# Reading finished sums over two neighbouring PSUM banks in one instruction

**Trace summary.** The page is one execution under the profiler, slowest core; times in us unless marked ns, Lnnn a source line. Parts: engine busy times, 40 slices in busy tenths (PEclk is TensorE's granted clock), DMA queues, the critical chain, the costliest instruction groups (busy, mean ns, idle before and its releaser), DMA issues. The chain is left out here.

```text
span 1978.6 us, 29323 instructions
## 1 busy us (share of the span) xinstructions
PE 1888.8 (95%) x8696; PEld 1545.9 (78%) x8696; DVE 1561.8 (79%) x2554; ACT 1038.2 (52%) x1805; POOL 670.2 (34%) x455
## 2 busy tenths in 40 slices
PE   6898899999999999999999999999999999999998
PEld 4776677877878888878888788878888788887887
DVE  7898898768676887888788797888878888887434
ACT  5565566656665456444564455544555445643331
POOL 4665665243221532226131352215322261223100
PEclk8899999999999999999999999999999999999999
DMA  3666877778798776786777777867767867768877
GB/s 137 242 227 236 287 267 245 250 267 283 259 306 292 248 254 209 254 275 203 257 248 242 260 215 243 268 229 247 248 203 263 277 212 249 233 235 272 271 264 257
DMA packets 173817, 491.55 MB, mean 248 GB/s; under 512 B 19794, under 2 KB 24018, under 8 KB 165330
## 3 DMA queue, kind: packets, MB, share of 16 engines
q1 hardware_dynamic: 173650, 489.52, 74.2%
HBM read 407.13 MB, written 82.31 MB: 247 GB/s over the span
## 5 line engine op out<-in xcount | busy, mean ns | idle before, releaser
L901 DVE TENSOR_TENSOR right<-raw,right 128x512 fp32r<-128x512 f32 x616 | 516.6, 844 | 319.4 <-ACT right L801 316.5
L1152 PE MATMUL main_ps<-right,left 128*128 128x512 f32 x1824 | 735.5, 403 | 17.3 <-DVE acc L983 11.5
L1154 PE MATMUL main_ps<-right,left 128*128 128x512 f32 x1824 | 717.1, 393 | 0.0
L1153 PE MATMUL main_ps<-right,left 128*128 128x512 f32 x1824 | 715.7, 392 | 0.0
L801 ACT CAST right<-raw 128x512 fp32r<-128x512 f32 x616 | 379.6, 620 | 509.6 <-PE main_ps L1154 308.7
L652 POOL TENSOR_TENSOR x_lo<-rows,x_hi 128x512 fp32r<-128x512 f32 x128 | 179.7, 1404 | 728.8 <-ACT x_hi L762 728.8
L1152 PEld LDWEIGHTS main_ps<-right,left 128*128 128x128 f32 x1824 | 344.8, 189 | 86.9 <-DVE acc L983 14.1
L1154 PEld LDWEIGHTS main_ps<-right,left 128*128 128x128 f32 x1824 | 344.4, 189 | 76.6
L1153 PEld LDWEIGHTS main_ps<-right,left 128*128 128x128 f32 x1824 | 345.9, 190 | 63.3
L657 POOL TENSOR_TENSOR rows<-rows,masked 128x512 f32<-128x512 f32 x128 | 195.0, 1523 | 366.4 <-DVE masked L936 366.4
L966 DVE STREAM_TRANSPOSE x1t<-rows 32x256 f32<-32x256 f32 x656 | 285.8, 436 | 10.6
(11 more groups left out here) (96 smaller groups left out, 2172.6 us busy)
## 6 DMA issues: line engine op xcount, KB each, us to landing
right<-right_kept SPq DMA_DIRECT2D x360, 512.0 KB, 5.0
raw<-w SPq DMA_DIRECT2D x320, 256.0 KB, 4.0
raw<-right_sums SPq DMA_DIRECT2D x256, 256.0 KB, 4.5
out<-acc SPq DMA_DIRECT2D x64, 512.0 KB, 7.9
rows<-x SPq DMA_DIRECT2D x31, 1024.0 KB, 7.3
right_kept<-right SPq DMA_DIRECT2D x60, 512.0 KB, 4.4
sums<-w SPq DMA_DIRECT2D x16, 1024.0 KB, 6.1
right_sums<-sums SPq DMA_DIRECT2D x16, 1024.0 KB, 5.5
```

The source lines that it names most:

```text
L901: return nc.vector.tensor_tensor(out_, whole, head.bitcast(F32), ALU.subtract)
L1152: nc.tensor.matmul(out_, left_hi, right_hi, start=start, stop=False, skip_group_check=resumed)
L1153: nc.tensor.matmul(out_, left_hi, right_lo, start=False, stop=False, skip_group_check=resumed)
L1154: return nc.tensor.matmul(out_, left_lo, right_hi, start=False, stop=stop, skip_group_check=resumed)
```

**Timings so far.**

- time, median of 3: 1981.01 us (1978.58 to 1983.89)
- profiled execution: 1980.44 us, span 1978.6 us
- TensorE matmuls: 1888.8 us busy, 95%
- VectorE: 1561.8 us busy, 79%
- ScalarE: 1038.2 us busy, 52%
- DMA: mean 248 GB/s

**Task.**

```python
# layer 0 (W, b picked by session; cmask and tmask by length)
h = gelu(einsum('bct,bch->bht', x * cmask, W) + b)
x = x + (einsum('bht,hs->bst', h, W2) + b2) * tmask
# layer 1
base = einsum('btd,od->bto', x, W)
weights = softmax(top_k(x @ Wr.T + bias, 2))
lora = einsum('bter,bte,eor->bto', einsum('btd,erd->bter', x, A), gates, B)
x = x + base + 2.0 * lora
```

**Change tried.** The four banks become one PSUM tensor, so that the two banks of a column half j are neighbours. One instruction of 2 x 512 columns reads both. It waits for the end of the whole tile (`w_used`), where the read of bank 0 used to wait for the tile's first three matmuls alone (`main_ready`, which goes away). The count of finished reads goes up once for both banks, so TensorE waits for the one read of both before it writes either of them. The matmuls and all other work stay as they are.

```diff
         rank_sums = nc.dram_tensor("rank_sums", (2, P, CHUNK), F32, kind="Internal").ap()
         right_kept = nc.dram_tensor("right_kept", (N // 2, P, 2, CHUNK), F32, kind="Internal").ap()
 
-        main_ps = [ctx.enter_context(nc.psum_tensor(f"main_ps{b}", [P, CHUNK], F32)) for b in range(GROUP)]
+        main_all = ctx.enter_context(nc.psum_tensor("main_all", [P, GROUP, CHUNK], F32))
+        main_ps = [main_all[:, b] for b in range(GROUP)]
         layer0_ps = [ctx.enter_context(nc.psum_tensor(f"layer0_ps{h}", [P, CHUNK], F32)) for h in range(HALVES)]
         side_ps = ctx.enter_context(nc.psum_tensor("side_ps", [P, CHUNK], F32))
 
...
             count = [sum(e[1] in engine for e in FIRST_ENDS), sum(e[1] in engine for e in ENDS)]
             return 0 if known(g, 0) else count[0] + count[1] * (g - 1)
 
-        def wait_bank(engine, g, i, t, j):
-            end = ends(g)[i][0]
-            if t == 0:
-                engine.wait_ge(main_ready, 2 * (ends_before(g, ("act", "ve")) + i) + j + 1)
-            else:
-                engine.wait_ge(w_used, tile_no(g, last_tile_of(g, end, j)) + 1)
-
-        def wait_evicted(engine, g, i, t, j):
+        def wait_banks(engine, g, i, j):
+
+            engine.wait_ge(w_used, tile_no(g, last_tile_of(g, ends(g)[i][0], j)) + 1)
+
+        def banks(j):
+            return main_all[:, 2 * j:2 * j + 2]
+
+        def wait_evicted(engine, g, i, j):
 
             who = ends(g)[i][1]
             mine = sum(e[1] == who for e in ends(g)[:i])
             engine.wait_ge(act_evicted if who == "act" else ve_evicted,
-                           4 * (ends_before(g, (who,)) + mine) + 2 * j + t + 1)
+                           2 * (ends_before(g, (who,)) + mine) + j + 1)
 
         def evictions_at(g, n, who):
 
...
 
             def evict(g, i, j):
                 _, _, name, _ = ends(g)[i]
-                for t in range(PAIR):
-                    wait_bank(sc, g, i, t, j)
-                    if j == 0 and t == 0 and not known(g, 0) and all(e[2] != name for e in ends(g)[:i]):
-                        sc.wait_ge(stored[name], PAIR * DMA * g)
-                    nc.scalar.copy(acc[:, area[name], t, j * CHUNK:(j + 1) * CHUNK], bank(t, j)[:]
-                                   ).then_inc(act_evicted, 1)
+                wait_banks(sc, g, i, j)
+                if j == 0 and not known(g, 0) and all(e[2] != name for e in ends(g)[:i]):
+                    sc.wait_ge(stored[name], PAIR * DMA * g)
+                nc.scalar.copy(acc[:, area[name], :, j * CHUNK:(j + 1) * CHUNK], banks(j)).then_inc(act_evicted, 1)
 
             def gated_heads(g, half):
                 sc.wait_ge(gated_turned, 2 * g + half + 1)
...
             def copy_turned(q):
                 ve.wait_ge(first_turned, q + 1)
                 c, t = q // CHUNKS, q % CHUNKS
-                nc.vector.tensor_copy(x1t[:, c, t * CHUNK:(t + 1) * CHUNK], main_ps[q % GROUP][:]
+                nc.vector.tensor_copy(x1t[:, c, t * CHUNK:(t + 1) * CHUNK], main_ps[q % GROUP]
                                       ).then_inc(first_copied, 1)
 
             def evict(g, i, j):
                 _, _, name, _ = ends(g)[i]
                 before = [e for e in range(i) if ends(g)[e][2] == name][-1]
-                for t in range(PAIR):
-                    wait_bank(ve, g, i, t, j)
-                    wait_evicted(ve, g, before, t, j)
-                    to = acc[:, area[name], t, j * CHUNK:(j + 1) * CHUNK]
-                    nc.vector.tensor_tensor(to, to, bank(t, j)[:], ALU.add).then_inc(ve_evicted, 1)
+                wait_banks(ve, g, i, j)
+                wait_evicted(ve, g, before, j)
+                to = acc[:, area[name], :, j * CHUNK:(j + 1) * CHUNK]
+                nc.vector.tensor_tensor(to, to, banks(j), ALU.add).then_inc(ve_evicted, 1)
 
             def keep_side(g, half):
 
...
                 resumed = any(begun <= last_tile_of(g, end, j) < n for end, *_ in ends(g))
                 for t in range(PAIR):
                     wait_read(g, n, t, j)
-                    last = product(bank(t, j)[:], *left_of(g, n, t), right[:, n % W_SLOTS, 0], right[:, n % W_SLOTS, 1],
+                    last = product(bank(t, j), *left_of(g, n, t), right[:, n % W_SLOTS, 0], right[:, n % W_SLOTS, 1],
                                    starts, is_end, resumed)
-                    if t == 0 and is_end:
-                        last.then_inc(main_ready, 1)
                 last.then_inc(w_used, 1)
 
             def wait_read(g, n, t, j):
...
                 if not mine:
                     if not known(g, 0):
                         before = 0 if known(g, 1) else 2
-                        wait_evicted(pe, g - 1, len(ends(before)) - 1, t, j)
+                        wait_evicted(pe, g - 1, len(ends(before)) - 1, j)
                     return
                 for i, (end, *_) in enumerate(ends(g)):
                     if last_tile_of(g, end, j) == mine[-1]:
-                        wait_evicted(pe, g, i, t, j)
+                        wait_evicted(pe, g, i, j)
 
             def turn_gated(g, half):
                 pe.wait_ge(gated_ready, 2 * g + half + 1)
```

More of the change, by code:

```diff
@@ L244, in build @@
         w_used = sem("w_used")
-        main_ready = sem("main_ready")
         act_evicted = sem("act_evicted")
@@ L543, in store @@
                                .rearrange("a s d -> (a s) d") for t in range(PAIR)]
-                wait_evicted(sp, g, i, 1, 1)
+                wait_evicted(sp, g, i, 1)
                 for t in range(PAIR):
```

**Predicted.** TensorE was taken to bound the kernel. Later release at eight group ends (4 us) plus later starts (1 to 3 us), less 1 to 3 us given back, made about +4 us: 1985 us, range 1977 to 1995.

**After the run.** About level: a run takes 0.21% more time than it did.

The changed kernel took 1985.08 us (1979.58 to 1990.17, 20 runs) beside 1980.46 us for the kernel before (1976.67 to 1983.89, 20 runs): a ratio of 1.0021, 95% interval 1.0013 to 1.0029. It is slower by about 0.2%, that is 4 us. How much of the 4 us is there each time stays loose.

What follows compares the result with a forecast made beforehand.

Steps and rivals of the forecast that it cites:

- That the first bank would be given back 0.53 us later, and TensorE would pay it: At a group's end, TensorE waits until the merged add has read the second half too: 1.21 instead of 0.68 us.
- That eight group ends would cost 0.45 us each, 4 us in all: At each group's end only the last wait's delay stays, some 0.45 us; eight groups give 4 us.
- That places where VectorE is prompt would add 1 to 3 us: Where VectorE is prompt, the add starts later, waiting for the whole tile, with one other tile between: another 1 to 3 us.
- That 19.0 us of TensorE's waits were for VectorE's add: At group ends, TensorE stands still until VectorE's add onto acc frees a bank: 19.0 us in 11 waits.
- That shorter waits for act_lo and VectorE's saving would give back 1 to 3 us: VectorE's saving (5 us, only partly counting) and TensorE's shorter waits for act_lo afterwards give back 1 to 3 us.
- That the merged add would take 1.21 us: On VectorE, a merged add takes about 0.68 + 0.53 = 1.21 us, taking 74 x 0.07, or 5 us, from VectorE.
- That ScalarE's side does not matter: ScalarE's 128 copies of 589 ns become 64; ScalarE has room, and its saving is off the path.
- The size: Whole kernel: about +4 us, 1985 us; chances: slower by over 0.3% 0.35, within 0.3% 0.52, faster 0.13.

**Why the prediction was right in its sum and wrong in where the time goes.**

The prediction said +4 us, 1985 us, most likely within 0.3%; the first measurement gave 1985.08 us beside 1980.46, the second 1982.19 beside 1981.64. **The main cause of the time lost is the later release of the first PSUM bank after VectorE's merged add at the low-rank ends: in the traces it costs about 3 us from group 2 to the end.** From the add's start to TensorE's next matmul it was 0.73 us with one add for each bank and is 1.27 us with one add for both, and TensorE stands there waiting. That the sum came to the measured 4 us is in part luck: its main term was not where the time went, and the places that did cost made up for it. The whole times do not show the cause as the traces do (see the last point).

- *That the first bank would be given back 0.53 us later, and TensorE would pay it.* Right. At tile 84, the first after the low-rank tiles of a group's middle, the changed kernel falls back by 0.47 us in each of groups 2 to 6, in both of its traces. With nothing merged, and TensorE made to wait for the second bank's read, it is 0.59 us each time. With the adds at these ends back to one for each bank it is -0.06, and the stretch from group 2 to the end goes from +3.3 us over the kernel before to +0.3, on the same chip and with all other reads merged.
- *That eight group ends would cost 0.45 us each, 4 us in all.* This step failed, and it carried the sum (8 x 0.45 is in fact 3.6). At four ends, from group 2 to group 6, TensorE jumps back to the start of its loop, 3.3 to 4.1 us by the jump's record, and idles until it is over: 9.85 us in all before, 3.89 after. The later matmuls went into that idle time, and over these four ends the kernel fell back by nothing on the whole (+0.03, -0.09, -0.31 and +0.25 us). Past the end of group 6, where no jump follows, it lost 1.3 us. So did all five kernels traced with the bank given back late (the changed kernel twice and three variants), and none of the five with it given back early. Of the changed kernel's 1.3 us, 0.52 came by the later release, and most of the rest because after the longer stop TensorE's matmuls followed each other at 0.43 us instead of 0.23. The granted clock was 0.67 from 1788 to 1791 us where it was 1.00 before. In the last group the kernel fell back by only 0.17 us at the same tile, and what the first two group ends cost stays open.
- *That places where VectorE is prompt would add 1 to 3 us.* Mis-sized and misnamed. The place that costs most over the kernel is tile 84 (5 x 0.47 = 2.35 us in groups 2 to 6), and VectorE is late there, not prompt: the low-rank tile was finished more than a microsecond before the add began. It is late because it stands idle for an operand that ScalarE casts (1.56 us in group 3), and not because it is busy. Waiting for the whole tile, alone, took 1981.46 us (ratio 1.0002) and made no step there in groups 2 to 6. It made one of 0.48 us in the last group only: there ScalarE's later reads reach VectorE through that operand, while in the groups before a wait of ScalarE for layer 0 takes the delay up (1.21 us for 1.69).
- *That 19.0 us of TensorE's waits were for VectorE's add.* Misread. 9.85 of them are the four gaps of the loop jump, which the view puts down to VectorE's add as the last semaphore that came. The same sum of waits fell to 17.6 us while the kernel grew slower.
- *That shorter waits for act_lo and VectorE's saving would give back 1 to 3 us.* Not shown. The waits for act_lo fell from 39.1 to 35.9 us, but from 210 us on, where they fell from 28.6 to 25.0, they were 23.5 with nothing merged and the bank given back late. From 630 us on they hardly changed (5.1 and 4.8).
- *That the merged add would take 1.21 us.* Right: 1211 ns. VectorE's busy time on the adds fell by 6.0 us, for which 5 were forecast. The Trainium skill, in "VectorE: DVE Perf Modes", section on the TRN2 errata, puts the fixed part of a VectorE instruction that reads PSUM at 120 cycles of 0.96 GHz, so by that page merging two would save 0.125 us (estimate). Here two neighbouring adds took 1.28 us together against 1.21 merged, so 0.07 us was there to be saved, as they overlap.
- *That ScalarE's side does not matter.* Right. With its copies alone merged the kernel took 1981.99 us (ratio 1.0005, interval 0.9991 to 1.0019) and had no step in groups 2 to 6, and one of 0.33 us in the last group.
- *The size.* The trace holds about +3 us from group 2 to the end (3.2 and 3.3 in the changed kernel's two traces, 2.6 and 3.4 with both engines' or VectorE's reads merged, 2.0 with nothing merged and the release late; -1.1 to +1.3 in the five variants that give the bank back early). The changed kernel measured 1.0021 and 1.0007 over the kernel before, and both engines' reads merged with the old count kept 1.0008. The whole times do not tell the two kinds of kernel apart: the five with the late release lie at 1.0003 to 1.0021, the five with the early one at 0.9989 to 1.0005, and going back to the early release at the low-rank ends took the kernel from 1979.91 us to 1979.51 on one chip and from 1982.19 to 1982.31 on another, where a gain of about 3 us was expected. So the loss of about 3 us is shown for the part of the trace from group 2 on, and that putting the release back wins it for the whole kernel is not shown. What groups 0 and 1 do beside this is open: at the start of group 2 the ten traces lie between -6.7 and +3.2 us of the kernel before, one trace for each, and whether VectorE's saving gives something back there can't be told from them. With VectorE's adds alone merged the whole took 1980.84 us (ratio 1.0003), with the steps in its trace.

**What to carry to other kernels.**

Merging two reads into one also merges what they give back: where the writer waits for the buffer, look at the time from the read's *start* to the first piece given back, not at the read's total. Merge where other work lies between the read and the next write (here the ends with two tiles between showed no step from group 2 to group 6), and keep the pieces apart where the buffer comes round at once. And before a delay is multiplied by the number of its places, look at what stands next on the waiting engine: an idle gap with another cause, such as a loop jump, swallows it.

**What the runs showed of the hardware that was not expected.**

TensorE's jump back in a loop of some 120 tiles took 3.3 to 4.1 us on its sequencer, in both kernels, and left the matmuls idle for 2.31 to 2.65 us before the change. The same instruction's record where the loop ends and nothing is jumped to is 0.08 us long. The Trainium skill, "Runtime: NRT & Kernel Launch", section on instruction fetch mechanics, says that a taken branch whose target is not in the fetch window forces a DMA fetch before execution goes on. The jump's length and the 0.08 us without one would fit that, but no run separates a fetch from other causes. The 108 ns for a compare-and-branch in "Advanced Engine Details and Errata" of the Trainium skill, section on control flow timing, is near the record without a jump and far below those with one.

The half microsecond of stop can also cost clock. Granted clock (PEclk) in four stretches around the end of group 3, first before, then after:

```profile
core 0: us, PE busy (x), PEclk, DMA share, GB/s
...
1085.00:1090.00 5.00, 3.52 (x15) 1.00 1.02 365
1090.00:1093.00 3.00, 2.54 (x10) 1.00 0.69 232
1093.00:1095.00 2.00, 1.49 (x7) 1.00 0.72 248
1095.00:1097.00 2.00, 0.00 (x0) 1.00 0.78 260
```

```profile
1085.00:1090.00 5.00, 4.17 (x17) 1.00 0.99 358
1090.00:1093.00 3.00, 1.52 (x6) 0.95 0.72 243
1093.00:1095.00 2.00, 2.00 (x5) 0.50 0.75 284
1095.00:1097.00 2.00, 1.88 (x6) 0.72 0.75 226
```

Here the clock fell to 0.50, the lower of its two levels (1.2 GHz), after an idle stretch of 2.02 us, and about eight matmuls ran at half speed. So it was, at the end of the stop or up to 1.3 us behind it, at the ends of groups 3 to 6 in all five traces with the late release, 20 times, after stops of 2.01 to 2.09 us. In the other five, with stops of 1.47 to 1.49 us there, the clock did not fall at these stops in any of the 20. The length of the stop alone does not settle it: at the end of group 2 it fell in two of the five late traces only, and the kernel before stood idle for 2.31 to 2.65 us at its four jumps, and the clock fell at one of them (the matmul of 0.79 us at 863.60). At the end of group 3 the jump hid the slow matmuls. At the end of group 6 it did not, and there the step of 0.5 us became one of 1.3.

An instruction of 2 x 512 columns over two PSUM banks showed no extra cost on either engine: 1.21 us on VectorE where two overlapping ones took 1.28, and 1.01 on ScalarE where two took 1.07.
